# Nucleus attention in one step of a graph network: probabilities split into two fp16 parts and turned by DMA

**Profile.** One profiled execution on the slowest core, in us unless ns is written; L12 is line 12 of the kernel. 1 busy time (PEld: TensorE's weight loads), 2 busy tenths in 40 slices (PEclk: granted clock), 3 DMA queues, 4 the chain that ended last, 5 costly groups with the idle time before them and its releaser, 6 DMA issues.

```text
span 2127.0 us, 36276 instructions
## 1 busy us (share of the span) xinstructions
PE 1859.8 (87%) x10984; PEld 1378.1 (65%) x10984; DVE 1703.2 (80%) x4231; ACT 1253.2 (59%) x2027; POOL 331.4 (16%) x765
## 2 busy tenths in 40 slices
PE   3999864999999999996846479999999999999997
PEld 2888732777777777775645156666666656666665
DVE  6444557888888888888882489999999999999996
ACT  5222255666666666664521658676777767686752
POOL 4000030000000000000000021313223231313130
PEclk9999967999999999998878689999999999999999
DMA  6899620110111111111003010101101010101022
GB/s 155 200 202 200 169 96 20 47 42 30 42 46 46 46 46 42 30 42 46 22 22 111 5 41 20 40 20 39 34 25 38 21 39 20 39 20 39 20 102 67
DMA packets 60619, 123.87 MB, mean 58 GB/s; under 512 B 13731, under 2 KB 45857, under 8 KB 60448
## 3 DMA queue, kind: packets, MB, share of 16 engines
q1 hardware_dynamic: 50000, 93.58, 13.0%
q0 software_dynamic: 3744, 22.14, 6.8%
q10 hardware_dynamic: 6832, 7.67, 1.0%
HBM read 107.99 MB, written 37.49 MB: 68 GB/s over the span
## 4 chain that ended last, share of the span: by engine, by line
DVE 35%; PE 28%; DVEq 13%; ACT 13%; issue 10%; ACTq 1%; DMA 0%; POOL 0%; POOLq 0%; SPq 0%
DVE scraps L1244 8%; DVE stats L1358 6%; DVE window L1244 5%; PE lg L965 4%; PE bank L1032 3%; PE bank L1011 3%; DVEq L1539 3%; ACT expo L752 3%; ACT turned L771 3%; ACT turned L769 3%; PE bank L986 3%; PE bank L1000 2%; DVE window L1401 2%; DVEq L1405 2%; PE bank L913 2%
## 5 line engine op out<-in xcount | busy, mean ns | idle before, releaser
L1011 PE MATMUL bank<-xcur,probs_t 128*128 128x256 f32 x2704 | 592.2, 379 | 0.0
L1011 PEld LDWEIGHTS bank<-xcur,probs_t 128*128 128x128 f32 x2704 | 509.7, 190 | 67.1
L805 ACT ACTIVATE probs_t<-bank 128x512 f32<-128x512 f32 (+1 forms) x364 | 190.2, 565 | 248.2 <-PE bank L1000 247.0
L1000 PE MATMUL bank<-ident,window 128*128 128x128 f32 x1352 | 200.7, 289 | 131.6 <-DVE kept_inv L1541 117.5
L1000 PEld LDWEIGHTS bank<-ident,window 128*128 128x128 f32 x1352 | 150.4, 145 | 231.2 <-DVE kept_inv L1541 141.3
L986 PE MATMUL bank<-both,s_tile 128*128 128x512 f16 x1352 | 300.1, 379 | 0.0
L1229 DVE TENSOR_SCALAR_CACHE_REDUCE expo<-lg 128x1024 f32 (+1 forms) x208 | 205.0, 1022 | 63.7 <-PE lg L965 53.1
L965 PE MATMUL lg<-k_t,q_tile 64*128 64x512 f32 (+1 forms) x832 | 197.5, 575 | 53.4 <-DVE expo L1229 25.2
L771 ACT ACTIVATE turned<-expo,found 128x3327 uint8<-128x3327 f32 x78 | 239.6, 3072 | 5.3
L769 ACT ACTIVATE turned<-expo,found 128x3327 uint8<-128x3327 f32 x78 | 239.3, 3068 | 3.8
L1358 DVE MAX8 stats<-window 128x8 f32<-128x208 f32 (+1 forms) x780 | 238.8, 384 | 0.0
(11 more groups left out here) (265 smaller groups left out, 2602.0 us busy)
## 6 DMA issues: line engine op xcount, KB each, us to landing
s_tile<-s_scratch SPq DMA_DIRECT2D x52, 832.0 KB, 4.5
expo<-in_adj POOLq DMA_DIRECT2D x25, 831.8 KB, 9.9
s_scratch<-s_tile SPq DMA_DIRECT2D x14, 832.0 KB, 9.5
s_scratch<-probs_t SPq DMA_DIRECT2D x6, 832.0 KB, 9.9
s_scratch<-window SPq DMA_DIRECT2D x6, 832.0 KB, 9.9
q_tile<-q_scratch SPq DMA_DIRECT2D x104, 32.0 KB, 2.1
xa_scratch<-ht ACTq DMA_DIRECT2D x26, 128.0 KB, 1.7
y_scratch<-y_tile SPq DMA_DIRECT2D x26, 128.0 KB, 1.7
```

The costliest lines, as they stand in the source:

```text
L805: A.activation(probs_t[:, k0 * P:(k0 + n) * P], flip_ps[g % 2][:, 0:n * P], ACT.Copy).then_inc(p_moved[s], 1)
L1000: last = T.transpose(flip_ps[g % 2][:, k * P:(k + 1) * P], window[:, (k0 + k) * P:(k0 + k + 1) * P], ident[:, :])
L1011: last = T.matmul(pv_ps[:, 0:D], probs_t[:, k * P:(k + 1) * P], xcur[:, k, :], start=(k == 0), stop=(k == NT - 1))
```

**Old kernel.**

| what | us |
|---|---|
| median time of three runs | 2127.34 |
| the profiled execution's own time | 2128.81 |
| its span in the trace | 2127.0 |
| first step: first to last kept_inv of the blocks, about | 362 to 1104 |
| its period, start of L1244 on `scraps` from one block to the next | 853.10 to 881.69 = 28.6 |
| VectorE busy, 600 to 820 us, of 220 | 193.7 |
| TensorE (PE) busy, same window | 213.9, granted clock 1.00 |
| ScalarE (ACT) busy, same window | 145.1 |
| TensorE's two longest idle stretches for kept_inv (1010 to 1110 us) | 52.4 together, longest 27.3 |
| its wait in the gap between the steps (1112 to 1260 us) | 26.2 for kept_inv, 19.2 for a DMA of q_tile, 13.9 for logits to be read |

**Task.**

```python
def _adj_from_feats(Xa, W1, W2, W3):
    Q, K = Xa @ W1, Xa @ W3
    logits = Q @ W2 @ K.T / TAU
    idx = jnp.argsort(-logits, axis=1)
    vals = jnp.take_along_axis(logits, idx, axis=1)
    csum = jnp.cumsum(jax.nn.softmax(vals, axis=1), axis=1)
    k_i = jnp.sum(csum < P_NUC, axis=1) + 1          # P_NUC = 0.9
    ...                                              # keep the first k_i of each row
    return jax.nn.softmax(masked, axis=1)
...
for s in range(STEPS):                               # STEPS = 2
    A = _adj_from_feats(Xa, W1, W2, W3)
    Xf = Rf @ Xf
    Xb = Rb @ Xb
    Xa = A @ Xa
    Z = Z + (Xf @ U1[s] + Xb @ U2[s] + Xa @ U3[s])
```

**Modification.** It acts on the first step. The kept probabilities, scaled by 2^15, are split by ScalarE in an fp16 high part (`high_part`) and by GpSimd in an fp16 rest (`probs_low`). Each part is turned by one transposing DMA on SyncE's queue (`turned_hi`, `turned_lo`), so TensorE's 26 transposes and ScalarE's seven copies go. TensorE multiplies both parts with both fp16 parts of the features: four fp16 products a tile where there was one fp32 product. VectorE's `evaluate` goes; ScalarE takes its place with a second look, and its first look reads every second column. `rank` sifts in two halves, with 14 groups of MAX8 in place of 13. The low part lies over the first half of `window`, so VectorE's write of the next block waits for the second DMA (`lo_turned`). TensorE and ScalarE work on the results of block t while VectorE works on a later block. The second step keeps its operations.

```diff
--- before.py
+++ after.py
...
@@ -27,28 +29,31 @@
 BITS = float(1 << 23)
 FIRST_T = (0.67657238, 1.78427799)
 FIRST_MEAN = (-0.63995741, -0.94682075)
-FIRST = (24.513, -121.681)
+TOP_BITS = 15
+TOP = float(1 << TOP_BITS)
+FIRST = tuple(c + TOP_BITS * (1.0 - f) for c, f in zip((24.513, -121.681), FIRST_T))
 MEAN_LEAST = -30.0
-UNDER_LEAST = 0x3A831000
-EVALS_SCALAR = (1, 2)
+EVALS_SCALAR = (2, 2)
 AIM = (12.8, 10.37)
 POWER = 1.995
 SCALAR_POWER = (1.746, 1.399)
 SCALAR_AIM = (0.273, 0.057)
 GUARD = 0.25
 SETTLED = 33.0
-CEILING = 1.0001
+CEILING = 1.0001 * TOP
 CLIMB = (1.01, 1.02, 1.05, 1.3, 3.0)
 
-WAYS = (13, 16)
+WAYS = (14, 16)
 BEST = 8 * max(WAYS)
 PICKS = (32, 40)
 MOST = max(PICKS)
 TAKE = 3.0e38
 MARGIN = 10.0
 TRIES = 4.0
-KEPT_AT = 20
-LATE_AFTER = ((2, 4), (1, 3))
+KEPT_AT = (10, 20)
+LATE_AFTER = (1, 3)
+LO_CHUNK = HALF // 2
+HEAD = LO_CHUNK // 2
 OVER = 1.000001
 
 HALVES = ((0, NT // 2), (NT // 2, NT))
@@ -101,12 +106,19 @@
         expo_all = sb("expo", [P, 2, NP])
         expo = [expo_all[:, b, :] for b in range(2)]
         natural = [expo[b][:, 0:NP // 2].bitcast(BF16) for b in range(2)]
-        window = sb("window", [P, NP + 8])
+        window_home = sb("window", [P, HEAD + NP + 8])
+        window = window_home[:, HEAD:HEAD + NP + 8]
+        turned_hi = sb("turned_hi", [P, NT, P], FP16)
+        turned_lo = sb("turned_lo", [P, NT, P], FP16)
 
         scraps = sb("scraps", [P, NP], mybir.dt.uint8)
         terms = scraps[:, 0:N]
-        flags_row = scraps[0:1, 0:4 * P].bitcast(FP32)
         probs_t = sb("probs_t", [P, NP])
+        natural_hi = probs_t[:, 0:HALF].bitcast(FP16)
+        natural_lo = window_home[:, 0:HALF].bitcast(FP16)
+        sieve = probs_t[:, HALF:NP]
+        flags_row = [sieve[0:1, 0:P], scraps[0:1, 0:4 * P].bitcast(FP32)]
+        unread = sieve[:, 0:N // 4 + 1].bitcast(mybir.dt.uint8)[:, 0:N]
         q_stage = sb("q_stage", [P, P])
 
         ident_bf = q_stage[:, 0:P // 2].bitcast(BF16)
...
-                    sp.dma_start(beta_sb, spread(beta)).then_inc(gamma_in, DMA)
+            def load_q(s, m, b):
+                for h in range(2):
+                    sp.dma_start(q_tile[b][DA * h:DA * (h + 1), :], dram_tile(q_dram[s], tile_of(m, b))).then_inc(q_in[s][b], DMA)
+
+            for b in range(2):
+                sp.wait_ge(team_stored[b], DMA * stores_of(NTEAM + (NTEAM + b) % 2))
+            for b in range(2):
+                load_q(0, 0, b)
+            for b in range(2):
+                sp.dma_start(flat(s_tile[b][:, :, :]), s_dram[tile_of(0, b)]).then_inc(s_in[0][b], DMA)
+            for t in range(2, 4):
+                sp.wait_ge(logits_ready[0], (t - 1) * NL)
+                load_q(0, t // 2, t % 2)
+
+            def move_flags(t):
+                sp.wait_ge(flags_ready[0], t + 1)
+                sp.dma_start(flags_row[0], astray[:, :]).then_inc(flags_in[0], DMA)
+
+            def store_y(t):
+                sp.wait_ge(x_added, t + 1)
+                sp.dma_start(y_dram[tile_of(t // 2, t % 2)], y_tile[:, :]).then_inc(y_stored[0], DMA)
+
+            move_flags(0)
+            for t in range(NT):
+                if t > 0:
+                    sp.wait_ge(pv_done[0], t)
+                sp.wait_ge(hi_made, 2 * t + 2)
+                sp.dma_start_transpose(turned_hi[:, :, :], natural_hi[:, :]).then_inc(hi_turned, DMA)
+                if t + 4 < NT:
+                    sp.wait_ge(logits_ready[0], (t + 3) * NL)
+                    load_q(0, t // 2 + 2, t % 2)
+                sp.wait_ge(lo_made, t + 1)
+                sp.dma_start_transpose(turned_lo[:, :, :], natural_lo[:, :]).then_inc(lo_turned, DMA)
+                if t + 1 < NT:
+                    move_flags(t + 1)
+                if t > 0:
+                    store_y(t - 1)
+            store_y(NT - 1)
+
+            for b in range(2):
+                sp.wait_ge(xa_stored[0][b], DMA * (NT // 2 + 1))
+            sp.wait_ge(y_stored[0], DMA * (NT + 1))
+            sp.wait_ge(y_done[0], NT + 1)
...
                 last.then_inc(low_second, 1)
 
             pool.wait_ge(x1_stored, DMA * NTEAM)
-            def low_parts(t, m, b):
+            def diffused_low(t, m, b):
                 pool.wait_ge(fb_ready[0], t + 2)
                 G.tensor_tensor(tile4(both, tile_of(m, b), 1), xfb[:, :], tile4(both, tile_of(m, b), 0), ALU.subtract).then_inc(lo_ready[0], 1)
+
+            def probs_low(t):
+                for c in range(NP // LO_CHUNK):
+                    cols = slice(c * LO_CHUNK, (c + 1) * LO_CHUNK)
+                    if c > 0:
+                        pool.drain()
+                    if c % 2 == 0:
+                        pool.wait_ge(hi_made, t * 2 + c // 2 + 1)
+                    last = G.tensor_tensor(natural_lo[:, cols], window[:, cols], natural_hi[:, cols], ALU.subtract)
+                last.then_inc(lo_made, 1)
+
+            def add_x(t, m, b):
                 pool.wait_ge(y_out[0], t + 2)
                 G.tensor_tensor(y_tile[:, :], y_tile[:, :], tile3(xcur, tile_of(m, b)), ALU.add).then_inc(x_added, 1)
-            tiles_loop(pool, low_parts)
+
+            def low_parts(t, m, b):
+                probs_low(t)
+                if not (isinstance(t, int) and t == 0):
+                    diffused_low(t, m, b)
+                    add_x(t - 1, m - 1 + b, 1 - b)
+
+            diffused_low(0, 0, 0)
+            skewed_loop(pool, low_parts)
+            add_x(NT - 1, NT // 2 - 1, 1)
 
             def twice(two):
...
-                                 bias=SCALAR_POWER[s] * (SCALAR_AIM[s] * BITS - 256.0 * BITS))
+                                 bias=SCALAR_POWER[s] * ((SCALAR_AIM[s] - (1 - s)) * BITS - 256.0 * BITS))
                     act.drain()
 
                 def refine(b, r):
 
-                    if r >= EVALS_SCALAR[s]:
-                        return
-                    A.activation(unused, expo[b][:, 0:N], ACT.Sign, scale=-1.0, bias=tried[b][r], accum_out=signs[:, :])
+                    every = 2 if s == 0 and r == 0 else 1
+                    seen, sample = unused[s][:, 0:-(-N // every)], expo[b][:, 0:N:every]
+                    A.activation(seen, sample, ACT.Sign, scale=-1.0, bias=tried[b][r], accum_out=signs[:, :])
+                    if s == 0 and r == 1:
+                        A.activation(goal_at[:, :], tried[b][1], ACT.Identity, scale=AIM[0] + GUARD, bias=slack[b])
                     act.drain()
-                    A.activation(unused, expo[b][:, 0:N], ACT.Relu, scale=-1.0, bias=tried[b][r], accum_out=lack[:, :])
-                    A.activation(neg_count[:, :], signs[:, :], ACT.Copy, scale=-0.5, bias=-N / 2.0 - GUARD)
+                    A.activation(seen, sample, ACT.Relu, scale=-1.0, bias=tried[b][r], accum_out=lack[:, :])
+                    A.activation(neg_count[:, :], signs[:, :], ACT.Copy, scale=-0.5, bias=-(-(-N // every)) / 2.0 - GUARD / every)
+                    if s == 0 and r == 1:
+                        A.activation(last_bias[:, :], goal_at.bitcast(I32), ACT.Copy, scale=POWER, bias=-POWER * 256.0 * BITS)
                     act.drain()
                     last = A.activation(minus_under[b][r], neg_count[:, :], ACT.Identity, scale=tried[b][r], bias=lack[:, :])
                     if s == 1 and r == 1:
                         last.then_inc(expo_ready[1], 1)
                         return
                     act.drain()
-                    A.activation(step_by[:, :], minus_under[b][r].bitcast(I32), ACT.Identity, scale=-SCALAR_POWER[s], bias=bias[:, :])
+                    power, by, after = (POWER, last_bias, last_cut[b]) if r == 1 else (SCALAR_POWER[s], bias, tried[b][1])
+                    A.activation(step_by[:, :], minus_under[b][r].bitcast(I32), ACT.Identity, scale=-power, bias=by[:, :])
                     act.drain()
-                    last = A.activation(tried[b][r + 1].bitcast(I32), tried[b][r].bitcast(I32), ACT.Identity, bias=step_by[:, :])
-                    if s == 0:
+                    last = A.activation(after.bitcast(I32), tried[b][r].bitcast(I32), ACT.Identity, bias=step_by[:, :])
+                    if r == 1:
                         last.then_inc(expo_ready[0], 1)
                     act.drain()
...
@@ -797,57 +862,108 @@
                         last = A.activation(tile4(both, tile_of(m, b), 0), xfb[:, :], ACT.Copy)
                     last.then_inc(fb_ready[s], 1)
 
+                def high_part(t):
+                    act.wait_ge(probs_ready[0], t + 1)
+                    act.wait_ge(hi_turned, t * DMA + DMA)
+                    for h in range(2):
+                        cols = slice(h * HALF, (h + 1) * HALF)
+                        A.activation(natural_hi[:, cols], window[:, cols], ACT.Copy).then_inc(hi_made, 1)
+
+                def attended(t, m, b):
+                    act.wait_ge(pv_done[0], t + 1)
...
+                    A.activation(flat(xfbt[:, :, :]), flip_ps[1][:, :], ACT.Copy)
```

(181 more changed lines are left out.)

216 lines of the change are left out of this document (87 added, 129 removed).

**Predicted.** TensorE was taken to bound the first step before (27.8 of 28.6 us a block), ScalarE to be longest after. 2127 - 42 (period) - 25 (block spared) + 15 (step's end) = 2075 us, 8 times in 10 between 2000 and 2150.

**Effect.** The edit saved 2.2% of the run time.

The changed kernel takes 2080.57 us (2080.47 to 2080.82) where the kernel before took 2127.32 in the same session: a ratio of 0.978, with a 95% interval of 0.9763 to 0.9797. The profiled span is 2078.9 us.

The account below looks back on a forecast made before the run.

Parts of the forecast that it names:

- TensorE's load: First step, per block: loses fp32 products of 11.4 us and transposes of 3.8, new products take 12.2; falls to 24.8 us.
- ScalarE's load: First step, per block: loses 3.7 us of copies, gains 3.3, 3.1 and 1.5; 23.1 us, near 25.6 with gaps, the longest.
- VectorE's load: First step, per block: loses one pass of 3.7 us and small operations, to about 21.3 us and some 2 of gaps.
- The period: First step's 26 blocks: 27.0 us a block in place of 28.6, 26 x 1.6 = 42 us off.
- the chain over three blocks: First step: three engines almost level and chained over three blocks, so a period of 27.0 us was taken, above ScalarE's 25.6.
- A block spared: Two blocks ranked again cost TensorE 52.4 us; another cut and 14 groups may spare one, counted as 25 us off.
- The step's end: End of the first step: the skew costs about 15 us, for high part, two turns and products then exposed.
- The risk named, the loop over `window`: First step: DMAs of 4.5 to 8 us hide; 12 us each sets period 33, time about 2231; slower given 0.23.

**Why the prediction was right, and where it was only lucky.**

The prediction was 2075 us by a period of 27.0 us in the first step, minus 25 us for a block no longer ranked again, plus 15 at the step's end. The changed kernel took 2080.57 us after 2127.32, ratio 0.978.

**The main cause: the first step's period fell from 28.68 to 26.41 us a block, because TensorE (27.9 to 24.8 us busy) and VectorE (25.2 to 23.9) were relieved together, and the new order lets ScalarE take on work (18.9 to 22.9) without holding TensorE up.** VectorE sets the new period: it waits for no other engine, and its 23.9 us with 2.5 between its own operations are the 26.4. One part alone does not pay. With the transposing DMAs, fp16 products and the skew (TensorE and ScalarE finish a block while VectorE works on a later one), but the search pass left on VectorE, the kernel took 2238 us; VectorE again waited for no other engine, and 4.0 of its 32.6 us a block were delays behind GpSimd's new work. With only the search moved to ScalarE and the old order, it took 2229. With the whole change and TensorE's load put back by 3 us of products, it took 2105: about half of the gain is lost again, though TensorE was then busy without a gap at 27.3 us a block. The old order left it idle for 0.8 us of each 28.7. With the whole change but ScalarE's first look over every column, 2122.

**TensorE's load: right.** The products were priced by fp16 products of the same width, and TensorE at 24.8 us a block; the trace has 206.8 us in 220, which is 24.8 a period.

**ScalarE's load: right, its rank wrong.** It was put at 23.1 us busy and 25.6 with its gaps, and called the longest. It has 22.9 us busy. With three of the four GpSimd pieces of the low part left out, ScalarE waited for no other engine and the period was 25.6; with 2.5 us more of looks it hardly waited (0.5 us in 220) and the period was 28.1. Both put its whole sequence at 25.6. But in the changed kernel the longest was VectorE.

**VectorE's load: mis-sized by 2.6 us a block, the step that failed.** It was put at 21.3 us; it has 23.9 (199.6 in 220). 1.9 of the difference are the two sifting passes, the operations that pick out the values below the cut: they take 2.92 us on average where the same instruction takes 1.95 with GpSimd idle. About 0.4 more is the sift in two halves (two of 1.95 us for one of 3.68) and 14 groups of MAX8 in place of 13. GpSimd's new work was costed as if it lay beside VectorE for nothing. It doesn't: a VectorE pass that reads two operands is delayed by the rest of the GpSimd instruction in flight, less 0.2 us. In one block the passes took 3.21 and 2.77 us with 1.46 and 1.02 us of a GpSimd piece left when they started. With three of GpSimd's four pieces left out the passes fell to a mean of 2.06 us, the period to 25.6 and the time to 2062, with DMA, cast and products all there. So that contention costs about 18.5 us of the result (2080.57 less 2062.02) in this kernel, where ScalarE's 25.6 us a block bound next. The Trainium skill ("SBUF — State Buffer", "SBUF: two separate sides") states that GpSimd and VectorE have a port pair in common, "an exclusive lock, not a bandwidth split", which GpSimd, a VectorE operation in a two-port mode or one with two SBUF inputs holds for its whole instruction when it starts first. The trace agrees: the two-input passes wait, the MAX8 operations, with one input, keep 2.25 us for seven beside a running piece, and one GpSimd addition that takes 0.72 us alone took 2.46 beside a VectorE pass. Two inputs are not needed for a wait: a copy of three columns, with one input, took 1263 ns in place of 159 behind a GpSimd piece.

**The period: 27.0 foretold, 26.4 measured, and close by luck.** The prediction added 1.4 us to ScalarE's 25.6 for the chain over three blocks, by no row. No such allowance was due: VectorE waited for no other engine at 26.4 us, nor ScalarE at 25.6 with GpSimd's pieces left out, while TensorE stood 11.3 us in 220 for VectorE's copies of the logits. The allowance covered what had been left out of VectorE's load, which was foretold as 23.3 with its gaps and is 26.4.

**A block spared: wrong by 27 us.** The prediction took 25 us off in the hope that one of the two blocks that are ranked a second time would be settled at once. Both are ranked again in the changed kernel, and each still costs 27 to 29 us over a period (53.8 and 55.2 us); before it was 27. There was no row for the hope.

**The step's end: 15 us foretold, 3.9 measured.** From kept_inv, VectorE's last operation on a block, to the last product with the weights the last block takes 27.5 us and took 23.9. The prediction counted the new stages and forgot that the old transposes and products were exposed there too.

So where the prediction took off 42 us for the period and 25 for the block and added 15 at the end, the traces have about 54 off, 2 added and 4 added. The total is within 6 us because the misses cancel.

**The risk named, the loop over `window`: the mechanism is real, its price was not due.** VectorE may write a block's probabilities to `window` only when the second transposing DMA of the block before has read it; the prediction named 12 us a DMA as the case in which the change would lose. The transposing DMAs land in 5.8 and 4.9 us. In the traced block the low part is turned 17.6 us after kept_inv and VectorE writes 4.1 us later, so it waits for nothing. The room was about 4 us. With GpSimd's work cut in eight pieces it ended 3 us later in every second block, which alone would fit; but there the DMA also lay beside the load of S and landed after 8.1 us where it has 4.9, so VectorE waited 2.5 us for it, and the kernel took 2105.

**Why the order matters.** With the search moved but the old order kept, ScalarE's second look stood between its copy of the attended rows and its copy of the turned ones, and TensorE needs the second for its next work. TensorE waited 3.55 us in a round, and the round grew to 31.7 to 34.5 us: 4.8 us more than before on average, 3.1 of them TensorE's idle time and 1.7 its products at a lower clock. In the changed kernel the attended rows of block t are taken out a block later, ahead of the looks, and TensorE's products wait 1.6 us in 220 for the turned ones (its weight loads 8.4). That it is the skew alone which undoes the ring stays argued: it was not run apart from the transposing DMAs.

**What to carry to other kernels.**

Where three engines are within 10% of each other, price all of them after the change, and the order as well: one half of the change took 2238 us and the other 2229, both together 2081, against 2127 before. Work moved to GpSimd is not free for VectorE: look which two-operand passes and which small copies will lie beside it, add the rest of the GpSimd instruction in flight to each, and don't cut it finer before you have seen what waits for its end, and which transfer its DMA would then meet. Take nothing off for data-dependent repeats unless the rule that triggers them changes.

**What the runs showed of the hardware.**

- The wait of VectorE behind GpSimd reaches very short operations, with one input too: a copy of 128x3 took 1263 ns in place of 159, and a 128x32 operation 1083 in place of 240, each with a GpSimd instruction in flight. Seven MAX8 operations beside a GpSimd piece kept their 2.25 us.
- A transposing DMA of 851,968 bytes between two places in SBUF landed in 4.9 to 5.8 us (medians). With another load of the same size issued 2.2 us behind it, it took 8.1, and that load 5.8 in place of 4.4.
- After a wait of 3.55 us TensorE's granted clock fell from 1.00 (2.4 GHz) to 0.81 and then 0.58 in the next two stretches, means between the levels of 2.4 and 1.2 GHz, and twelve products with the weights took 4.44 us in place of 2.76 at full clock: a short stall on TensorE cost a second time.
